# Causal attention with a gated FFN on Trainium2: scores of two units issued one behind the other

## The edit

The loop over units goes in steps of two. Both score steps are appended one behind the other, then the `av` steps in arrears, then the Q and FFN steps that the credit of both units allows. With 7 `eT` buffers, two `sT` buffers and LAG and HOLD as before, only the order of the list differs. Every group has an even number of units, so a pair never spans two groups.

```diff
-        for u, (c, P, jb) in enumerate(units):
-            now["u"] = u
+
+        for u in range(0, NU, 2):
+            c, P, jb = units[u]
+            now["u"] = u + 1
             while ("q", c, P) not in have:
                 step()
-            if jb == min(2, 4 * c + 1):
+            if jb == (2 if c else 0):
                 seq.append(("res", self.group[c, P]))
-            seq.append(("sc", u))
-            pend.append(u)
-            due(u)
-            if not (units[pend[0]][2] == 0 and len(pend) <= LAG + HOLD):
-                for _ in range(2):
-                    if len(pend) > LAG:
-                        av(pend.pop(0))
-            credit += room[u] * pace(u)
+            for v in (u, u + 1):
+                seq.append(("sc", v))
+                pend.append(v)
+            due(u + 1)
+            while len(pend) > LAG and not (units[pend[0]][2] == 0 and len(pend) <= LAG + HOLD):
+                av(pend.pop(0))
+            credit += (room[u] + room[u + 1]) * pace(u)
             while now["n"] < len(steps) and credit >= steps[now["n"]]["w"]:
```

## The program it belongs to

```python
xn = layernorm(x)                              # eps 1e-5, no weights
q, k, v = split(xn @ Wqkv)                     # 16 heads; k is read as (B, H, Dh, S)
a = softmax(causal(q @ k / 8))
s = a @ v
amax = max(abs(xn), rows);  xs = max(amax, 1e-6) / 127
f = (round(xn / xs) @ w8.T) * xs * wscale + bias
out = x + s * silu(f)
```

## Where the time went without the edit

| | |
|---|---|
| time, median of 3 | 728.49 us (726.1 to 728.5) |
| the profiled execution's own time | 727.69 us |
| span of its slowest core (core 5) | 726.1 us |
| spans of the eight cores | 721.0 to 726.1 us |
| mean granted TensorE clock of the cores | 0.972 to 0.980 |
| PE busy | 651.5 us (90%) |
| ACT busy | 578.2 us (80%), of it Exp 504.4 us (576 of them, mean 975 ns) |
| POOL, DVE busy | 211.5 us (29%), 327.8 us (45%) |
| mask on GpSimd (L393) | 128 of them, mean 438 ns |
| chain that ended last | PE 46%, ACT 37%, issue 9%, DMA 5% |

### Profiler output for the unedited kernel

The page is one execution under the profiler, slowest core; times in us unless marked ns, Lnnn a source line. Parts: engine busy times, 40 slices in busy tenths (PEclk is TensorE's granted clock), DMA queues, the critical chain, the costliest instruction groups (busy, mean ns, idle before and its releaser), DMA issues.

```text
span 726.1 us, 20144 instructions; the slowest of 8 cores (721.0 to 726.1 us)
## 1 busy us (share of the span) xinstructions
PE 651.5 (90%) x7680; PEld 350.5 (48%) x7680; DVE 327.8 (45%) x609; ACT 578.2 (80%) x673; POOL 211.5 (29%) x329
## 2 busy tenths in 40 slices
PE   1299999999999999999999999999998999999883
PEld 0167677664445444444444444444444444444442
DVE  2156666665643543433443444334434444444333
ACT  2044444436899999999999989999988999999882
POOL 2132222231222221421422232222223233334454
PEclk9999999999999999999999989999989999999985
DMA  8939343501230202202202120222221222142223
GB/s 160 189 97 253 121 142 118 176 30 46 73 87 4 88 21 69 60 2 88 60 16 74 60 60 2 89 60 60 59 60 59 60 60 60 32 116 60 59 74 103
DMA packets 47693, 56.38 MB, mean 78 GB/s; under 512 B 2288, under 2 KB 39152, under 8 KB 47600
## 3 DMA queue, kind: packets, MB, share of 16 engines
q1 hardware_dynamic: 43008, 50.34, 23.1%
q0 software_dynamic: 4160, 4.19, 4.0%
q10 hardware_dynamic: 432, 0.56, 0.5%
HBM read 49.32 MB, written 8.39 MB: 79 GB/s over the span
## 4 chain that ended last, share of the span: by engine, by line
PE 46%; ACT 37%; issue 9%; DMA 5%; POOL 2%; DVE 1%; POOLq 0%; ACTq 0%; DVEq 0%
ACT eT L519 35%; PE sT L615 11%; PE O L634 10%; PE O L567 8%; PE sT L557 8%; DMA Wv<-wv 5%; PE pm L587 4%; PE pm L599 2%; PE pm L542 2%; ACT th L513 2%; PE pm L576 1%; POOL eT L393 1%; POOL z L387 1%; DVE on L490 0%; DVE on L482 0%
## 5 line engine op out<-in xcount | busy, mean ns | idle before, releaser
L519 ACT ACTIVATE eT<-sT 128x1024 bf16<-128x1024 f32 (+1 forms) x576 | 504.4, 975 | 29.9 <-PE sT L615 25.3
L634 PE MATMUL O<-v_aug,eT 128*128 128x65 bf16 x4224 | 221.5, 196 | 13.7 <-POOL eT L393 12.1
L634 PEld LDWEIGHTS O<-v_aug,eT 128*128 128x128 bf16 x4224 | 159.2, 98 | 123.1 <-issue 118.1
L615 PE MATMUL sT<-xnT,kT 64*128 64x512 bf16 (+3 forms) x896 | 169.9, 372 | 19.0 <-ACT eT L519 14.4
L615 PEld LDWEIGHTS sT<-xnT,kT 64*128 64x128 bf16 x896 | 48.8, 93 | 120.2 <-issue 113.6
L393 POOL TENSOR_SCALAR_AFFINE_SELECT eT<-eT 128x256 bf16<-128x256 bf16 x128 | 53.5, 438 | 157.9 <-ACT eT L519 156.7
L599 PE MATMUL pm<-w8s,xqT 128*128 128x512 bf16 x256 | 92.4, 381 | 0.9 <-DVE xqT L453 0.9
L587 PE MATMUL pm<-xnT,Wq 128*128 128x512 bf16 x256 | 93.1, 391 | 0.0
L508 ACT ACTIVATE v_aug<-O 128x512 bf16<-128x512 f32 x32 | 19.2, 600 | 86.7 <-PE O L567 86.7
L557 PE MATMUL sT<-Wk,xnT 128*64 128x256 bf16 x1024 | 63.7, 279 | 13.3 <-DMA Wk<-wk 13.3
L467 DVE SCALAR_TENSOR_TENSOR z<-pm,xsc,wscB 128x512 f32<-128x512 f32 x32 | 24.0, 750 | 107.4 <-PE pm L599 107.2
(11 more groups left out here) (39 smaller groups left out, 431.2 us busy)
## 6 DMA issues: line engine op xcount, KB each, us to landing
xst<-x SPq DMA_DIRECT2D x32, 512.0 KB, 3.5
x<-x SPq DMA_DIRECT2D x32, 512.0 KB, 4.1
xres<-xr SPq DMA_DIRECT2D x32, 256.0 KB, 4.2
out<-outs SPq DMA_DIRECT2D x32, 256.0 KB, 2.6
Wk<-wk POOLq DMA_DIRECT2D x1, 1024.0 KB, 28.8
Wv<-wv POOLq DMA_DIRECT2D x1, 1024.0 KB, 32.8
Wq<-wq POOLq DMA_DIRECT2D x1, 1024.0 KB, 15.2
w8s<-w POOLq DMA_DIRECT2D x1, 1024.0 KB, 19.1
```

Of the source, the lines that this page charges most:

```text
L519: a.activation(eT[u % NE][:].rearrange("p (b n) -> p b n", b=2)[:, :, o:512], sT[u % 2][:].rearrange("p (b n) -> p b n", b=2)[:, :, o:512] ...
L615: ins = t.matmul(sT[u % 2][:, 512 * h + o:512 * h + 512], kT[64 * h:64 * h + 64, P, 128 * jb:128 * jb + 128], qT[c][64 * h:64 * h + 64, P, ...
L634: ins = t.matmul(O[:, 512 * h + 65 * it:512 * h + 65 * it + 65], eT[u % NE][:, 512 * h + 128 * it:512 * h + 128 * it + 128], v_aug[:, jb, ...
```

## Measured

New time over old: 1.032, so slower.

The kernel with the change takes 750.0 us (749.3 to 751.4) beside 727.3 us for the kernel before; the ratio is 1.032, 95% interval 1.028 to 1.035. It is slower by 22.7 us, where 721 us was forecast, and lies outside the range of 709 to 734.

A forecast was written before the change was run, and what follows sets the result against it. ScalarE was taken as the bound in the attention part; its 20.7 us of waits for scores, with new gaps of 9 and 4 us, would become about 13: 728.5 - 7.5 = 721 us, range 709 to 734.

The forecast's parts named there:

- ScalarE is the bound, and its waits for scores are at most 20.7 us to give back: Attention part from about 170 us: ScalarE sets the pace; its 44 gaps, 20.7 us, are the most any TensorE reordering returns.
- Four passages between matmul shapes become two, 0.21 us per pair, at most 60 us of TensorE's time: TensorE, 288 pairs: each shape change costs about 0.11 us; two fewer per pair save 0.21 us, at most 60 us.
- becomes idle time of TensorE before the second scores: TensorE within a pair: nearly all of the at most 60 us saved turns into waiting, since ScalarE sets the pace.
- Three or four Q and FFN matmuls bunch, 4 us: Places where three or four Q and FFN matmuls bunch: a few more ScalarE gaps, 4 us.
- the next scores: After the diagonal pair: 0.3 us for the following scores, beside two full AVs of 0.5 us, against 0.8 us of ScalarE work.
- A gap of 0.3 us at each of the 32 group ends, 9 us in all: After each group's diagonal pair with its short Exps: ScalarE runs dry for about 0.3 us, 9 us over 32 groups.
- The 20.7 us shrink to about 13 us: ScalarE's waits for scores in the attention part: fall from 20.7 to about 13 us, the forecast gain of 7.5 us.
- The strongest way to the other side: the bunched work reaches past the two Exps in hand in many pairs, about 738 us: If passages cost no less, bunched AVs and fillers add 0.05 us in each of 288 pairs; slower by over 0.5% given 0.20.

## Afterwards

### Why the prediction failed

In what follows a score step is the two matmuls whose result an Exp reads, and an AV the up to 8 matmuls that take that Exp's result. A unit is one score step, its Exp and its AV; Q and FFN matmuls fill in between. The main cause of the slower time: with both score steps issued together, everything else of two units stands in one stretch between the second score step and the next one, 1.36 us from score to score with two AVs and two Q or FFN matmuls, and it takes another 0.5 us from the start of a score step until its Exp starts. With two score buffers ScalarE has at most two Exps of 0.92 us in hand, so it runs dry again and again: 41.6 us of waiting for scores in 108 gaps, where the kernel before had 20.7 us in 44. Moving the Q and FFN matmuls of a pair between its two score steps, with nothing else changed, brought 723.8 us beside 727.6 us for the kernel before. Putting a single short AV matmul between the scores, so that they no longer stood side by side while the stretch stayed, left the kernel at 1.034 times the kernel before.

Point by point:

- "ScalarE is the bound, and its waits for scores are at most 20.7 us to give back": the first half is right, and the more reason to look first at what the change does to ScalarE's supply. The second isn't a firm limit, since an Exp behind a gap also loses 0.10 us of overlap with the one before; the order with Q and FFN matmuls between the scores left the waits nearly as they were (25.6 against 26.7 us) and made ScalarE busy for 3.9 us less.
- "Four passages between matmul shapes become two, 0.21 us per pair, at most 60 us of TensorE's time": real but idle. TensorE's busy time fell from 651.5 to 622.5 us, 29 of the 60 us, and its waits for Exps rose from 17.6 to 71.4 us. That the gain would turn into waiting was said as well, in the words that it "becomes idle time of TensorE before the second scores". What the sum didn't do is to ask what that idle time displaces: TensorE stands still for up to 0.5 us at a place where before it did AVs and Q and FFN matmuls, and does these later, when ScalarE is short of scores.
- "Three or four Q and FFN matmuls bunch, 4 us": this is the term that failed most. Inside the groups the gaps grew from 7.1 to 22.3 us (means of six cores, full clock), and it takes no unusual bunch. Of the pairs with two AVs, those with two steps already show a mean gap of 0.060 us (490 of them), those with three 0.161 us; with three AVs and two steps it is 0.345 us. With two AVs and a single step there is none. The price left out was the way from scores to Exp, 0.49 to 0.50 us in the trace against the 0.3 us that the sum gave to "the next scores".
- "A gap of 0.3 us at each of the 32 group ends, 9 us in all": too small as the total that it stood for. The trace has 16.4 us there, and the kernel before had 9.9 us already. Of the 6.5 us of growth, part stands ahead of each group's first Exp (mean gap 0.47 us beside 0.36 us) and part is new, ahead of the last but one (0.14 us beside none). Setting one AV between the last two score steps of each group gave no gain (752.4 us), since it put off the last score step by what it took from the stretch behind; so this 6.5 us is read from the traces and not shown by a run.
- "The 20.7 us shrink to about 13 us": the sum let all old gaps vanish and kept only its two new terms, without a reason for it. Even the order with Q and FFN matmuls between the scores, the fastest with all its work, kept 25.6 us in all.
- "The strongest way to the other side: the bunched work reaches past the two Exps in hand in many pairs, about 738 us": this is the mechanism that was found, though it was made to hang on the passages costing no less, which is not what happened, and was priced at 0.05 us per pair and without the group ends. (0.05 us in 288 pairs are 14.4 us, which on top of 728.5 us would be 743 us, not 738.)

The Trainium skill's page "TensorEngine Tiling (Array Packing)", in its section on key properties, says that a change of tiling mode drains the engine. By that rule pairing the scores saves drains, and the trace agrees that pairing saves time, though it shows no drain as such. Side by side and without a wait, two score steps start 0.54 us ahead of the AV behind them, where two single ones took 0.32 us each:

```profile
302.24 0.61 PE L616 MATMUL sT<-xnT,kT 64*128 64x512 bf16 x4
302.78 0.48 PE L635 MATMUL O<-v_aug,eT 128*128 128x65 bf16 x10
```

The saving fell to an engine that had to wait anyway.

The Trainium skill's page "TensorE: Matmul & The Clock Gate", in its section on the latency of a single matmul, gives (398 + N) / 2.4 ns at the full clock, an estimate of 379 ns for 512 columns. This case's trace has 0.38 us for a single 512-column matmul and 0.39 us for a score step, which agrees, but the profile models where a matmul ends, so it is no independent check. Another matmul in an unbroken run adds 0.21 us. What is measured from start to start is 0.49 to 0.50 us from a score step to its Exp, so the wait of an Exp goes by the longer of the two times.

What stays open: how the loss divides exactly. Leaving out three of eight matmuls of every Q and FFN product made the pair order 743.0 us and the unit order 721.7 us, still 21 us apart. The stretches that became short (1.14 us) had no gap in 410 cases, but others stayed long, the group ends stayed, and TensorE spent 24.5 us at the lower clock beside 11.4 us.

### What to carry to other kernels

When two engines hand work through two buffers, count from the last hand-over of a batch to the first of the next, latency to the consumer's start included, and hold that against what the consumer can have in hand. Batching producers saves switching on the producer but lengthens just this stretch; if the consumer is the bound, the saving is worth nothing, and once the stretch and the latency pass what the consumer has in hand, the stretch costs. Filler work belongs between the hand-overs, where the producer would wait for a buffer: here the same pairs with the fillers between the two score steps went from 3% slower to 0.6% faster.

### What the runs showed of the hardware

- From the start of a score step (two matmuls of 512 columns side by side, 0.39 us) to the start of the Exp that waits for it are 0.49 to 0.50 us, at the full clock.
- A gap costs ScalarE more than it shows. An Exp of 1024 columns takes 1.02 us alone and 0.92 us behind another, so four Exps with a shown gap of 0.16 us took 3.93 us instead of 3.67 us. The Trainium skill's page "ScalarE: Activation LUTs", in its section on what ACT_TABLE_LOAD costs, says that activations in a row overlap by about 93 ns; the trace agrees with 0.10 us.
- Less work for TensorE did not go with a steadier clock. With three of eight Q and FFN matmuls left out of the pair order it was granted 1.2 GHz for 24.5 us of the attention part, the last 20 units apart, instead of 7.4 us with all of them; with the Q and FFN matmuls between the scores it was 1.1 us (means of six cores of one profiled execution each). In the 10 us before four of the falls on core 5 of the first of these, TensorE was busy for 7.1 to 7.8 us. The mean granted clock over the cores says the same in all four executions of each: 0.967 to 0.970 with the matmuls left out, 0.981 to 0.983 with the change, 0.982 to 0.984 with the matmuls between the scores.
